# Context keys and half of the context values fetched while the first attention core runs, the values in pieces of 2048 tokens

### What is the reference?

```python
def _L0_xattn_ref(query, key, value):          # called with (layernorm(x), ctx_1024, ctx_1024)
    q = query.reshape(B, S, NUM_HEADS, HEAD_DIM).transpose(0, 2, 1, 3)
    k = key.reshape(B, S, NUM_HEADS, HEAD_DIM).transpose(0, 2, 1, 3)
    v = value.reshape(B, S, NUM_HEADS, HEAD_DIM).transpose(0, 2, 1, 3)
    scale = 1.0 / jnp.sqrt(jnp.asarray(HEAD_DIM, dtype=q.dtype))
    scores = jnp.einsum('bhqd,bhkd->bhqk', q, k) * scale
    attn = jax.nn.softmax(scores, axis=-1)
    out = jnp.einsum('bhqk,bhkd->bhqd', attn, v)
    return out.transpose(0, 2, 1, 3).reshape(B, S, HIDDEN_DIM)
x = x + _L0_attn_ref(_layernorm(x), ...)       # 16 heads, relative bias: "core0"
x = x + _L0_xattn_ref(_layernorm(x), ctx_1024, ctx_1024)   # 16 heads, no mask: "core1"
```

### Which lines change?

Keys: the four transfers at the head of proj1 are gone. SP issues eight of 512 KB in core0, each for four groups whose old keys ACT has read: after group(k) for k = 7, 11, ..., 31, and one after the loop. Values: the two chunk buffers become two buffers `g.turned` of 2048 tokens (four chunks), so there are four pieces, still of four transfers each, one for each `hh`, now 256 KB with rows of 8 KB. Pieces 0 and 1 are issued in core0 after group(1) and group(9); pieces 2 and 3 in proj1, when DVE has transposed the first four and the first eight chunks. SP's loop over the groups of core0 is unrolled. All sixteen early transfers count on one semaphore `s_ahead`, for which DVE and SP wait in proj1. In proj1 PSUM for products that it doesn't make, and the buffer `src`, are no longer set aside. core1 is called outside the scope of `turned`.

```diff
--- before.py
+++ after.py
@@ -43,6 +43,7 @@
 SHUT = -(2.0 ** 60)
 BIG = 3.0e38
 KEPT = SEQ // 2
+AHEAD = 4 * 2 + 8
 SM_SCALE = float(1.0 / np.sqrt(DH))
 TWO_PI = 2 * np.pi
 
@@ -220,6 +221,12 @@
 
 
 
+def turned_rows(io, hh, n):
+
+    rows = io["ctx_t"].rearrange("(r h d) t -> h r d t", h=4, d=DH)[hh]
+    return rows[:, :, bass.ts(n, 4 * CTOK)]
+
+
 def project_block(nc, g, io, tag, wq=None, wk=None, wv=None, ctx=None, by_place=False):
 
 
@@ -230,13 +237,14 @@
     with ExitStack() as stack:
         m = Mem(nc, stack, tag, g)
         xn = m.sb("xn", [PARTS, 2, CTOK])
-        src = m.sb("src", [PARTS, 2, CTOK])
-        other = m.sb("ctx", [PARTS, 2, CTOK]) if ctx is not None or wk is None else None
+        src = m.sb("src", [PARTS, 2, CTOK]) if wk is not None else None
+        other = m.sb("ctx", [PARTS, 2, CTOK]) if ctx is not None else None
         w = m.sb("w", [PARTS, 3, D])
         p_t = m.ps("p_t", [PARTS, 2, CTOK])
-        p_q = m.ps("p_q", [PARTS, 2, CTOK])
-        p_k = m.ps("p_k", [PARTS, 2, CTOK])
-        p_v = m.ps("p_v", [PARTS, 2, CTOK])
+        if wk is not None:
+            p_q = m.ps("p_q", [PARTS, 2, CTOK])
+            p_k = m.ps("p_k", [PARTS, 2, CTOK])
+            p_v = m.ps("p_v", [PARTS, 2, CTOK])
         s_w, s_xn, s_tr, s_src = (m.sem(n) for n in (
             "weights_in", "xn_ready", "transposed", "src_ready"))
         s_ctx = [m.sem(f"ctx_in{n}") for n in range(2)]
@@ -250,20 +258,12 @@
             def _(sp):
                 m.clear_old(sp)
                 if direct:
-                    for n in range(4):
-                        w4 = BATCH * SEQ // 4
-                        sp.dma_start(g.kt[:, n * w4:(n + 1) * w4],
-                                     io["ctx_t"][:, n * w4:(n + 1) * w4]).then_inc(s_w, 16)
-
-
-                    def turned(k, par):
-                        need(sp, s_out_v, k - 1)
+                    for n in range(2, 4):
+                        sp.wait_ge(s_out_v, 4 * (n - 1))
                         for hh in range(4):
-                            rows = io["ctx_t"].rearrange("(r h d) t -> h r d t", h=4, d=DH)[hh]
-                            sp.dma_start(other[32 * hh:32 * hh + 32, par, :],
-                                         rows[:, :, bass.ts(k, CTOK)]).then_inc(s_ctx[par], 16)
-                    sweep(sp, CHUNKS, 0, 0, turned)
-                    sp.wait_ge(s_w, 64)
+                            sp.dma_start(g.turned[32 * hh:32 * hh + 32, n % 2, :],
+                                         turned_rows(io, hh, n)).then_inc(s_ctx[n % 2], 16)
+                    sp.wait_ge(g.s_ahead, 16 * AHEAD)
                     return
                 for n, name in enumerate((wq, wk)):
                     sp.dma_start(w[:, n, :], io[name]).then_inc(s_w, 16)
@@ -282,7 +282,9 @@
 
             @block.vector
             def _(dve):
-                if not direct:
+                if direct:
+                    dve.wait_ge(g.s_ahead, 16 * AHEAD)
+                else:
                     nc.vector.memset(g.v2[:, :, :, :, DH], 1.0).then_inc(s_ones, 1)
 
                 def step(k, par):
@@ -296,14 +298,14 @@
                                 g.mean[:, bass.ts(t, 1)], g.rstd[:, bass.ts(t, 1)],
                                 ALU.subtract, ALU.mult).then_inc(s_xn, 1)
                     if inside(k, CHUNKS):
-                        if direct:
-                            need(dve, s_ctx[par], (k - par) * 32 + 64)
-                        else:
+                        if not direct:
                             need(dve, s_v, k + 1)
+                        elif k % 4 == 0 and k >= 8:
+                            dve.wait_ge(s_ctx[k // 4 % 2], 64)
                         nc.vector.transpose(
                             g.v2[:, k * CSEQ:(k + 1) * CSEQ, :, :, 0:DH].rearrange(
                                 "p b h r d -> p (b h) r d"),
-                            (other if direct else p_v)[:, par, :]).then_inc(s_out_v, 1)
+                            g.turned[:, k // 4 % 2, bass.ts(k % 4, CTOK)] if direct else p_v[:, par, :]).then_inc(s_out_v, 1)
                 for k in range(-2, CHUNKS):
                     step(k, k % 2)
 
@@ -450,7 +452,7 @@
                 repeat(dve, PAIRS, pair)
 
 
-def core_block(nc, g, io, tag, wo=None, bo=None, bias=False, mask=None):
+def core_block(nc, g, io, tag, wo=None, bo=None, bias=False, mask=None, ahead=False):
 
 
 
@@ -532,7 +534,23 @@
                             sp.dma_start(vb[rows, par, hh, :].rearrange("p (b c) -> p b c", c=VBAT),
                                          g.v2[rows, bass.ds(n * 4, 4), :, :, :].rearrange(
                                              "p b h r d -> p b (h r d)")).then_inc(s_vb[par], 16)
-                sweep(sp, GROUPS, 0, 1, group)
+                if not ahead:
+                    sweep(sp, GROUPS, 0, 1, group)
+                    return
+                for k in range(GROUPS + 1):
+                    group(k, k % 2)
+                    if k in (1, 9):
+                        for hh in range(4):
+                            sp.dma_start(g.turned[32 * hh:32 * hh + 32, k // 8, :],
+                                         turned_rows(io, hh, k // 8)).then_inc(g.s_ahead, 16)
+                    done = k - 3
+                    if done > 0 and done % 4 == 0:
+                        sp.wait_ge(s_kst, 4 * done)
+                        part = slice((done - 4) * 4 * SEQ, done * 4 * SEQ)
+                        sp.dma_start(g.kt[:, part], io["ctx_t"][:, part]).then_inc(g.s_ahead, 16)
+                sp.wait_ge(s_kst, 4 * GROUPS)
+                part = slice((GROUPS - 4) * 4 * SEQ, GROUPS * 4 * SEQ)
+                sp.dma_start(g.kt[:, part], io["ctx_t"][:, part]).then_inc(g.s_ahead, 16)
 
             @block.gpsimd
             def _(pool):
@@ -1605,11 +1623,13 @@
                 g.qi = Mem(nc, places, "place").sb("qi", [PARTS, SEQ, BATCH])
                 project_block(nc, g, io, "proj0", "a0_wq", "a0_wk", "a0_wv", by_place=True)
                 bias_block(nc, g, io)
-            core_block(nc, g, io, "core0", wo="a0_wo", bias=True)
-            if stages > 1:
+            g.s_ahead = nc.alloc_semaphore("context_ahead")
+            with ExitStack() as context:
+                g.turned = Mem(nc, context, "context").sb("turned", [PARTS, 2, 4 * CTOK])
+                core_block(nc, g, io, "core0", wo="a0_wo", bias=True, ahead=True)
                 norm_block(nc, g, "norm1")
                 project_block(nc, g, io, "proj1")
-                core_block(nc, g, io, "core1")
+            core_block(nc, g, io, "core1")
         if stages > 2:
             norm_block(nc, g, "norm2")
             experts_block(nc, g, io)
```

### What did one profiled run look like?

One profiled execution on the slowest core, in us unless ns is written; L12 is line 12 of the kernel. 1 busy time (PEld: TensorE's weight loads), 2 busy tenths in 40 slices (PEclk: granted clock), 3 DMA queues, 4 the chain that ended last, 5 costly groups with the idle time before them and its releaser, 6 DMA issues. The chain is left out here.

```text
span 2133.9 us, 47985 instructions
## 1 busy us (share of the span) xinstructions
PE 1775.2 (83%) x17794; PEld 1342.2 (63%) x17794; DVE 1174.5 (55%) x3134; ACT 1052.3 (49%) x1738; POOL 334.6 (16%) x344
## 2 busy tenths in 40 slices
PE   5878588882599779999999995999978888890499
PEld 2678476661477567777777774677654677670276
DVE  5323499984577614444444443777754555557633
ACT  4522466651588514444544442777746555550243
POOL 0000122220255400000000001011100333333011
PEclk9999799995799959999999996999999899995699
DMA  2399766543111200000000000000002111111001
GB/s 89 85 239 244 194 164 177 159 116 128 44 30 28 73 26 1 1 0 0 0 0 0 0 1 15 1 1 1 1 14 73 58 51 50 49 41 41 16 35 40
DMA packets 114465, 121.97 MB, mean 57 GB/s; under 512 B 15016, under 2 KB 103600, under 8 KB 111280
## 3 DMA queue, kind: packets, MB, share of 16 engines
q1 hardware_dynamic: 114352, 120.42, 20.0%
HBM read 68.47 MB, written 37.75 MB: 50 GB/s over the span
## 5 line engine op out<-in xcount | busy, mean ns | idle before, releaser
L959 DVE SCALAR_TENSOR_TENSOR g_x<-moe_p_y,moe_cw,g_x 128x128 f32 (+1 forms) x512 | 144.2, 345 | 265.6 <-PE moe_p_y L854 256.0
L595 DVE TRANSPOSE_TENSOR_REDUCE core_top<-core_p_s 128x32 bf16<-128x1024 f32 x192 | 239.7, 1248 | 79.0 <-PE core_p_s L717 76.6
L854 PEld LDWEIGHTS moe_p_y<-moe_w,moe_act_t 128*128 128x128 f32 x2048 | 247.5, 192 | 54.1 <-issue 53.7
L912 ACT ACTIVATE moe_act_t<-moe_p_h,moe_b 128x512 f32<-128x512 f32 x256 | 174.3, 687 | 208.5 <-PE moe_p_h L846 205.3
L642 ACT ACTIVATE core_prob<-core_p_s 128x1024 f32<-128x1024 f32 x192 | 196.8, 1025 | 160.6 <-PE core_p_s L687 158.2
L734 PE MATMUL core_p_o<-core_vb,core_prob 128*64 128x36 f32 x6144 | 221.1, 229 | 61.7 <-DVE core_on L628 60.6
L548 POOL TENSOR_TENSOR core_spread<-core_top,g_delta 128x512 bf16<-128x512 bf16 x192 | 200.2, 1043 | 430.2 <-DVE core_top L608 382.4
L734 PEld LDWEIGHTS core_p_o<-core_vb,core_prob 128*64 128x64 f32 x6144 | 200.7, 140 | 89.4 <-issue 63.7
L717 PEld LDWEIGHTS core_p_s<-core_qm,core_kst 64*128 64x128 f32 x3072 | 191.6, 192 | 94.4 <-issue 67.0
L717 PE MATMUL core_p_s<-core_qm,core_kst 64*128 64x128 f32 x3072 | 228.3, 290 | 26.3 <-ACT core_qm L660 26.3
L854 PE MATMUL moe_p_y<-moe_w,moe_act_t 128*128 128x128 f32 x2048 | 249.2, 275 | 0.0
(11 more groups left out here) (184 smaller groups left out, 2519.3 us busy)
## 6 DMA issues: line engine op xcount, KB each, us to landing
bias_scratch<-bias_keep SPq DMA_DIRECT2D x64, 512.0 KB, 7.4
core_bt<-bias_scratch SPq DMA_DIRECT2D x32, 1024.0 KB, 6.0
core_vb<-attn_v SPq DMA_DIRECT2D x384, 36.0 KB, 1.9
core_mt<-in_mask SPq DMA_DIRECT2D x64, 128.0 KB
g_x<-in_x SPq DMA_DIRECT2D x8, 512.0 KB, 7.0
attn_kt<-in_ctx_t SPq DMA_DIRECT2D x4, 1024.0 KB, 7.9
proj_ctx<-in_ctx_t SPq DMA_DIRECT2D x64, 64.0 KB
proj_ctx<-in_ctx_t SPq DMA_DIRECT2D x16, 256.0 KB, 2.6
```

Source lines behind the costliest of these rows:

```text
L595: v.tensor_reduce(top[:, par, :], p_s[:, slot, :, :].rearrange("p g (n c) -> p (g n) c", c=32), AX.X, ALU.max, apply_transpose=True).then_ ...
L854: last = mm(p_y[:, e % 2, u, :], act_t[:, e % 2, hb, u * D:(u + 1) * D], w3[:, e, hb, :], start=(hb == 0), stop=(hb == 1))
L912: nc.scalar.activation(act_t[:, e % 2, hb, :], p_h[:, e % 2, hb, :], ACT.Silu, bias=b12[:, 2 * e + hb:2 * e + hb + 1]).then_inc(s_a, 1)
L959: last = v.scalar_tensor_tensor(xt_, p_y[:, e % 2, u, :], cw[:, par, u, e:e + 1], xt_, ALU.mult, ALU.add)
```

### How fast was the old version?

| | |
|---|---|
| three timed runs | 2143.17, 2147.39, 2152.14 us; median 2147.39 |
| the profiled execution | 2135.67 us, its span 2133.9 us |
| mean granted TensorE clock | 0.917 |
| core0 | about 234 to 482 us of the span |
| norm1 | about 482.7 to 485 us |
| proj1 | about 485.3 to 556.4 us |
| core1 | from 556.7 us |

### What was predicted before the run?

DVE was taken to set core0's pace, and proj1 to be a stage of waits. Terms -35.5 (proj1) + 9.8 (pieces in core0) + 1.5 (clock) = -24.2 us, from 2147.39 to 2123 us; range 2102 to 2139.

### Faster or slower?

Change in run time: -0.69%.

The changed kernel takes 2130.12 us (median of 8 runs, 2125.72 to 2138.4); the kernel before took 2145.26 beside it (8 runs, 2140.46 to 2152.14). The ratio is 0.9931, 95% interval 0.9912 to 0.9949: 14.8 us faster, 10.9 to 18.9. The forecast was 24.2 us.

What follows compares the result with a forecast made beforehand.

Steps and rivals of the forecast that it cites:

- proj1 without its waits: In proj1: at 1.70 us of DVE a chunk, it would end at 512.8 against 556.38, 43.6 us less.
- pieces 2 and 3: In proj1: 10.1 us a piece leaves waits of 4.8 and 3.3 us before transposes 8 and 12; gain 35.5 us.
- Four engines: Value transfers: each piece is carried by four DMA engines at 26 GB/s each, 10.1 us a piece.
- Keys in core0 cost nothing: In core0: eight key transfers delay the next bias read by at most 1.3 us, within 3.5 us of slack; cost nothing.
- Pieces 0 and 1 in core0: In core0: each piece makes a following bias read late, by 4.7 and 5.1 us; cost 9.8 us.
- The clock: In core0: PE runs dry in the two stalls and its clock drops; cost 1.5 us, between 0 and 5.3.
- everything is hidden: Rival: values use all engines, 2.7 us a piece, no bias late; -43.6 us, 2104 us; chance 0.16.
- the pieces keep the old rate: Rival: 15.0 us a piece; proj1 gains 25.7, core0 loses 21.1; -4.6 us, 2143 us; chance 0.11.
- another chain: Rival in proj1: normalising, PE's transposes and ACT's copy run one after the other; -15 us, 2132 us; chance 0.06.
- SP's queue backs up: Rival in core0: each of seven key pieces costs 5.9 us, 41 in all; +17 us, 2164 us; chance 0.05.

Runs made afterwards that it cites:

- e5: Changed kernel with each value transfer read from 32 rows the host laid next to each other, still four transfers a piece; ratio 0.9792 to the kernel before.
- e7: Kernel before with only the keys moved into core0, in eight transfers; values in proj1 as before, 64 transfers; ratio 0.9958 to the kernel before.
- e1: Changed kernel without pieces 0 and 1 in core0: all four value pieces fetched in proj1, keys still in core0; ratio 0.9892 to the kernel before.
- e3: Changed kernel with context rows re-laid by the host, each value piece one transfer to 128 partitions; ratio 0.9799 to the kernel before.
- e6: Changed kernel with the eight transfers of pieces 0 and 1 issued one to every second group; ratio 0.9836 to the kernel before.
- e2: Changed kernel with the eight transfers of pieces 0 and 1 issued one to a group; ratio 0.9880 to the kernel before.

### Why was the prediction right, and where it was off?

*proj1 without its waits, pieces 2 and 3* were right. 35.5 us were forecast, 35.3 measured with norm1. The waits stand before transposes 8 and 12, 6.04 and 3.29 us for 4.8 and 3.3. From one chunk to the next DVE took 1.62 us, not 1.70, so it came to piece 2 0.6 us sooner; the piece came 0.6 us later after proj1's start than forecast, and so the wait is longer. The end hangs on the transfers. The two pieces landed 9.85 us apart (530.46 to 540.31), for 10.1.

*Four engines* was right, and taken from thin evidence (2.97 against 1.8 us); the share of 0.25, the four packets in flight and e5 show it. The rule of the Trainium skill, page "DMA: Bandwidth & Descriptors", section "Why a DMA increments its semaphore by 16 and not by 1", that the slowest dimensions of both sides set the number of engines, agrees with both: a share of 0.25 with 4 groups, of 1.02 with 32 rows.

*Keys in core0 cost nothing* was right (e7, e1).

*Pieces 0 and 1 in core0* had the right places and mechanism and the wrong size: 9.8 us forecast, 16.2 measured. The term that was too small is a piece's time on its four engines. It was priced at 10.1 us, as if the piece were alone; beside a bias read both slow down (195 GB/s at a share of 1.13), and the packets took 13.0 and 14.0 us. By the rows, bias 2 was issued at 252.48, 13.5 us into core0 (forecast 14.1), and used at 268.03: 15.6 us, for 13.5 by the forecast (248.1 to 261.6). Bias 10 was used 16.5 us after its issue, for 13.5 (8.5 to 22.0). That is 5 of the 6.4 us missed; the rest is bias 10, issued 0.9 us later after the read before it than the rows around group 11 gave (9.4 for 8.5) and due 0.4 sooner. *The clock* after the two waits was sized 1.5 us. core0's growth beyond its bias waits is 17.8 - 16.2 = 1.6, but its start was 0.8 us shorter this time: from the first instruction to the first addition 9.83 us before, 9.00 after. From the first addition on it grew by 18.6, that is 2.4 beyond the two waits, and DVE's waits for PE grew from 9.4 to 11.5. No run holds the clock apart from the stall itself, so 2.4 is what came with the waits, the clock's part not shown. The first addition after, and DVE's wait for PE before:

```profile
247.97 1.30 DVE L610 TENSOR_TENSOR core_p_s<-core_p_s,core_bt 128x512 f32<-128x512 f32 x2 [22.34 <-DMA core_bt<-bias_scratch]
```

```profile
DVE core_p_s L592 <- PE core_p_s L717: 9.4, 26, 1.6
```

The sum by stages is -17.5 where -24.2 was forecast, and the ratio says -14.8 (-10.9 to -18.9); the 2.7 us between are within the interval. Of the rivals, *everything is hidden* is what e3 and e5 reached by another source shape; *the pieces keep the old rate*, *another chain* and *SP's queue backs up* did not come, though SP did spend 13 us on four issues behind each piece, without a further wait for the bias.

Open: why a piece and a bias read slow each other, 0.45 for 0.31 us and 0.048 for 0.030 a packet. In e5 the packets of 16 engines that went to 32 partitions took 0.60, so a limit on the side of the target partitions is possible, but no run separated it from the reads.

### What carries over to other kernels?

Look at the DMA share of a stretch that moves one kind of transfer: a flat 0.25 was a quarter of the engines here, and a longer row or an earlier issue did not change that, but the shape of the access did (4 groups of 8 rows against 32 rows). Before a transfer is moved to a busier stage, ask which transfers will stand behind it on the same engines and how many microseconds these have to spare, 3.5 here. One transfer of 256 KB to every second group was free (e6), one to every group cost 4.9 us of waiting (e2), and four at once 16.2 in two places; the engine that bounds the stage pays. And measure each part alone: here one part of three cost 9 us, and re-laying the source gained 43 without touching the stage before.

### What was not expected of the hardware?

A 1 MB piece on all engines, but to 32 partitions at a time, moved at 227 GB/s (e5, 500 to 503 us); to 128 partitions it moved at 406 (e3, 499 to 501). A single issue on SP took up to 11.4 us when a bias read of 2048 packets of 512 bytes stood unfinished behind a piece. The granted clock fell to 0.50 while PE stood idle in each of the two waits (at about 268.0 and 332.9 us), and stayed there for 7 and 10 us; core0 lost about 2.4 us beyond the waits.
